# Scores on x as loaded, y copied across partitions, and separate result banks at the end of an attention kernel

## The diff under test

The scores read `raw`, x as it was loaded, in place of the normalised `g`: the mean adds the same to all scores of a column, which the softmax drops, and rstd goes onto y (onto the weights for the first group). `acc` is no longer preloaded: the first group adds z to `raw`. The lower half of partitions now holds pixels 0 to 4607 and the upper the rest, so that a load is contiguous per partition; x of the first image comes in five pieces in place of three, and the weights come behind it. `make_yv` makes half of y per group of partitions in two row groups, with v split over both; the other half of y is copied across partitions by DMA. In the last ten chunks the lower and upper rows of the second product write banks of their own, and `add_low_z` adds the lower one. Of the statistics, the deviation from the mean comes from a matmul with identity minus the mean matrix. Lines removed that stand in the kernel above are partly left out of this diff.

```diff
-LOAD = 3
+LOADS = ((0, 2), (2, 4), (4, 6), (6, 8), (8, 9))
 LOW_LAG = 10
 UP_LAG = LOW_LAG + 1
+V_AT, V_STEP, Y_AT = 192, 192, 256
...
         def _(sp):
...
+            for k, (j0, j1) in enumerate(LOADS):
+                sp.dma_start(raw[0:C, j0:j1, :], x_halves[0, 0, :, j0:j1, :]).then_inc(x0_loaded[k], 16)
             def load_group(batch, t, parity):
...
             load_group(0, 0, 0)
+            sp.dma_start(narrow_sb[:, :], narrow_weights).then_inc(narrow_loaded, 16)
             load_group(0, 1, 1)
+            def copy_y(t):
+                parity = t % 2
+                sp.wait_ge(yv_read, 2 * t + 1)
+                for h in range(2):
+                    own, other = slice(h * C, (h + 1) * C), slice((1 - h) * C, (2 - h) * C)
+                    sp.dma_start(y[other, parity, OWN:GM], y[own, parity, 0:OWN]).then_inc(y_copied[parity], 16)
             def load_stage(n):
...
                                  acc[h * C:(h + 1) * C, j, :]).then_inc(out_stored[j], 16)
...
+            def load_raw(j):
+                sp.wait_ge(scores_made, UNITS * SWAP + G * j + G)
                 for h in range(2):
-                    sp.dma_start(acc[h * C:(h + 1) * C, j, :], x_halves[1, h, :, j, :]).then_inc(acc_loaded[j], 16)
+                    sp.dma_start(raw[h * C:(h + 1) * C, j, :], x_halves[1, h, :, j, :]).then_inc(raw_loaded[j], 16)
             def turn(t):
                 if t + 2 < TG:
-                    sp.wait_ge(v_full, t + 1)
-                    sp.wait_ge(y_full, t + 1)
+                    sp.wait_ge(row0_full, t + 1)
+                    sp.wait_ge(row1_full, t + 1)
+                    sp.wait_ge(first_v_full, 1)
                     load_group((t + 2) // GROUPS, t + 2, t % 2)
                 if t == SWAP - 1:
-                    for n in range(NCH + 1):
+                    for n in range(NCH):
                         if n:
                             sp.wait_ge(bn_taken, NCH + n)
                         load_stage(n)
...
+                        if n == PREPARE + 1:
+                            copy_y(t + 1)
                 for j in range(NCH):
+                    if t == SWAP:
+                        load_raw(j)
+                    if j == PREPARE and t < TG - 1 and t != SWAP - 1:
+                        copy_y(t + 1)
                     if GROUPS <= t < GROUPS + 2:
                         c = NCH * t + j - ADD_LAG
                         if c // NCH == SWAP:
                             store(c)
-                        if c >= 1 and (c - 1) // NCH == SWAP:
-                            reload(c - 1)
             turns(turn)
...
                 if b == 0:
...
+                    if t == GROUPS:
+                        pe.wait_ge(raw_loaded[j], 32)
                     if t == 0 and j == 0:
-                        pe.wait_ge(yv_read, 2)
+                        pe.wait_ge(yv_read, 1)
                     if t and j == 0:
-                        pe.wait_ge(yv_read, 2 * t + 2)
+                        pe.wait_ge(yv_read, 2 * t + 1)
+                        pe.wait_ge(y_copied[t % 2], 32 * ((t + 1) // 2))
                 for r in range(2):
                     rows = slice(r * C, (r + 1) * C)
                     for half in range(2):
+                        m0 = (b * P + half * C + r * OWN) % GM
                         last = nc.tensor.matmul(
                             ring[half * C:(half + 1) * C, place_in, r * HALF:(r + 1) * HALF],
-                            y[rows, t % 2, b, half * C:(half + 1) * C], g[rows, j, :], start=True, stop=True)
+                            y[rows, t % 2, m0:m0 + C], raw[rows, j, :], start=True, stop=True)
                 last.then_inc(scores_made, 1)
...
                     last = nc.tensor.matmul(
-                        z_place(c)[h * C:(h + 1) * C, :], v_scaled[rows, group % 2, j, b, :],
+                        z_place(c, row)[h * C:(h + 1) * C, :], v_scaled[rows, group % 2, j, b, :],
                         probs[rows, c % SLOTS, b, h * HALF:(h + 1) * HALF], start=first, stop=final)
...
                         n = low - TAIL
-                        if n < 2 * RING:
-                            held = filled[len(filled) - RING + n // 2]
+                        if n < RING:
+                            held = filled[len(filled) - RING + n]
                             pe.wait_ge(probs_made, UNITS * held[1] + held[2] + 1)
                         else:
-                            pe.wait_ge(added, low - 2 * RING + 1)
+                            pe.wait_ge(added, low - RING + 1)
                 for b in range(G):
                     if has_low:
-                        last = second_product(0, low, b, b == 0, False)
+                        last = second_product(0, low, b, b == 0, low >= TAIL and b == G - 1)
                     if has_up:
-                        if b == 0:
+                        if b == 0 and up < TAIL:
                             pe.wait_ge(z_done, NCH * t + j - LOW_LAG)
-                        last = second_product(1, up, b, False, b == G - 1)
+                        last = second_product(1, up, b, up >= TAIL and b == 0, b == G - 1)
                     if b == G - 2:
                         between()
                 last.then_inc(z_done, 1)
...
+            def make_first_yv():
+                pe.wait_ge(group0_ready, 1)
+                pe.wait_ge(first_weights_made, 1)
+                last_of_row = [None, None]
+                for half in range(2):
+                    for r in range(2):
+                        rows = slice(r * C, (r + 1) * C)
+                        m0 = (half + r) % 2 * OWN
+                        last_of_row[r] = nc.tensor.matmul(
+                            ring[half * C:(half + 1) * C, 0, r * HALF:r * HALF + OWN],
+                            first_weights[rows, 0:C], x_group[rows, 0, m0:m0 + OWN], start=True, stop=True)
+                last_of_row[0].then_inc(row0_full, 1)
+                last_of_row[1].then_inc(row1_full, 1)
                 for b in range(G):
                     for half in range(2):
                         m0 = b * P + half * C
...
+                        last = nc.tensor.matmul(ring[half * C:(half + 1) * C, 1, b * C:(b + 1) * C],
+                                                x_group[0:C, 0, m0:m0 + C], first_weights[0:C, C:2 * C],
+                                                start=True, stop=True)
+                last.then_inc(first_v_full, 1)
+            def make_yv(t, place_in):
+                parity = t % 2
+                pe.wait_ge(group_ready, t)
+                for b in (0, 2, 1):
+                    r = b // 2
+                    rows = slice(r * C, (r + 1) * C)
+                    for half in range(2):
+                        m0 = b * P + half * C
+                        last = nc.tensor.matmul(
+                            ring[half * C:(half + 1) * C, place_in, V_AT + b * V_STEP:V_AT + b * V_STEP + C],
+                            x_group[rows, parity, m0:m0 + C], WX_T[rows, :], start=True, stop=True)
+                last_of_row = [None, None]
+                for half in range(2):
+                    for r in range(2):
+                        rows = slice(r * C, (r + 1) * C)
+                        m0 = half * OWN + r * OWN // 2
+                        at = r * HALF + Y_AT
+                        last_of_row[r] = nc.tensor.matmul(
+                            ring[half * C:(half + 1) * C, place_in, at:at + OWN // 2],
+                            A_T[rows, :], x_group[rows, parity, m0:m0 + OWN // 2], start=True, stop=True)
+                last_of_row[0].then_inc(row0_full, 1)
+                last_of_row[1].then_inc(row1_full, 1)
+            def make_means(batch, place_in):
+                stat = half_stat[:, batch, 0:1]
+                nc.tensor.matmul(ring[:, place_in, HALF:HALF + 1], norm_spread_sb, stat, start=True, stop=True
+                                 ).then_inc(spread_full, 1)
+                nc.tensor.matmul(ring[:, place_in, 0:1], norm_mean_sb, stat, start=True, stop=True
+                                 ).then_inc(mean_full, 1)
+            def make_variance(batch, place_in):
+                nc.tensor.matmul(ring[:, place_in, HALF:HALF + 1], norm_mean_sb, second[:, batch:batch + 1],
+                                 start=True, stop=True).then_inc(variance_full, 1)
+            pe.wait_ge(wide_loaded, 16)
+            pe.wait_ge(half_stat_made, 1)
+            make_means(0, 2)
+            pe.wait_ge(second_made, 1)
+            make_variance(0, 2)
+            pe.wait_ge(narrow_loaded, 16)
+            nc.tensor.matmul(ring[:, 1, 0:C], phi2_sb, theta2_sb[:, 0:C], start=True, stop=True)
+            nc.tensor.matmul(ring[:, 1, C:2 * C], theta2_sb, W_T_sb, start=True, stop=True)
+            nc.tensor.matmul(ring[:, 1, 2 * C:3 * C], theta_b_wide, W_T_sb, start=True, stop=True)
+            nc.tensor.matmul(ring[:, 1, 3 * C:3 * C + 1], theta2_sb, phi_b, start=True, stop=True
```

(185 more changed lines are left out.)

11 lines of the change are left out of this document (removed).

## The program it belongs to

```python
h = _gn(x)                                        # (v - mean) / sqrt(var + eps), per group
xt = conv1x1(h, theta_w, theta_b)...transpose(0, 2, 1)   # [B, N, C]
y = conv1x1(h, phi_w, phi_b).reshape(B, Cc, N)
scores = jnp.einsum('bnc,bcm->bnm', xt, y)
attn = jax.nn.softmax(scores, axis=1)             # over n, for each m
z = jnp.einsum('bnm,bmc->bnc', attn, xt)
out = x + conv1x1(z..., W_w, W_b)
```

## Baseline

| | before |
|---|---|
| time, median of 3 runs | 2314.55 us |
| profiled execution | 2315.22 us |
| its span | 2313.4 us |
| PE busy | 2278.1 us (98%) |
| DVE busy | 1914.0 us (83%) |
| ACT busy | 1485.5 us (64%) |
| POOL busy | 275.2 us (12%) |
| granted TensorE clock, mean | 0.998 |
| chain that ended last, PE | 93% |

### Profiler output for the unedited kernel

How to read it: one execution, slowest core, us unless ns; L and a number is a source line. 1 busy time by engine, 2 the same in 40 slices (tenths; PEclk the granted TensorE clock), 3 DMA queues, 4 the chain that set the end, 5 groups by cost and what they waited for, 6 DMA issues and landing times.

```text
span 2313.4 us, 49420 instructions
## 1 busy us (share of the span) xinstructions
PE 2278.1 (98%) x21520; PEld 1268.4 (55%) x21520; DVE 1914.0 (83%) x2166; ACT 1485.5 (64%) x2642; POOL 275.2 (12%) x214
## 2 busy tenths in 40 slices
PE   5999999999999999999999999999999999999999
PEld 1355555555555555555445555555555555555554
DVE  7888888888888888889878888888888888888884
ACT  5666666666666666666656666666666666666662
POOL 3100011000100010001410001000100011000100
PEclk9999999999999999999999999999999999999999
DMA  2000000000000000001130000000000000000001
GB/s 58 5 5 5 8 5 5 5 8 5 5 5 9 5 5 5 5 13 46 41 86 5 8 5 5 5 8 5 5 5 5 8 5 5 5 8 5 1 1 42
DMA packets 16426, 26.95 MB, mean 12 GB/s; under 512 B 3105, under 2 KB 9265, under 8 KB 16209
## 3 DMA queue, kind: packets, MB, share of 16 engines
q1 hardware_dynamic: 15504, 22.43, 3.7%
q10 hardware_dynamic: 624, 1.18, 0.2%
q0 software_dynamic: 80, 0.18, 0.0%
HBM read 19.06 MB, written 4.72 MB: 10 GB/s over the span
## 4 chain that ended last, share of the span: by engine, by line
PE 93%; issue 3%; DVE 1%; POOL 1%; DMA 0%; ACT 0%; SPq 0%; POOLq 0%
PE ring L273 46%; PE zbank L282 45%; PE ring L282 1%; POOL g L561 1%; DVE neg_max L475 1%; PE ring L326 1%; DMA acc<-x 0%; ACT probs L395 0%; PE ring L329 0%; POOL v_scaled L583 0%; DVE bn L515 0%; SPq L186 0%; PE ring L335 0%; DVE acc L467 0%; DVE y L438 0%
## 5 line engine op out<-in xcount | busy, mean ns | idle before, releaser
L395 ACT ACTIVATE probs<-ring,neg_max 128x1024 f32<-128x1024 f32 x1296 | 1433.5, 1111 | 790.1 <-DVE neg_max L475 790.1
L475 DVE TENSOR_REDUCE neg_max<-ring 128x1 f32<-128x1024 f32 x1296 | 1510.2, 1218 | 75.7 <-PE ring L273 74.7
L273 PE MATMUL ring<-g,y 64*64 64x512 f32 x10368 | 1342.1, 591 | 6.8 <-ACT probs L395 5.0
L282 PE MATMUL zbank<-probs,v_scaled 64*64 64x512 f32 x10128 | 1329.1, 590 | 5.6 <-POOL v_scaled L583 5.6
L273 PEld LDWEIGHTS ring<-g,y 64*64 64x64 f32 x10368 | 621.6, 133 | 528.6 <-issue 264.9
L282 PEld LDWEIGHTS zbank<-probs,v_scaled 64*64 64x64 f32 x10128 | 632.1, 133 | 457.7 <-issue 259.3
L470 DVE TENSOR_TENSOR acc<-zbank,acc 128x512 f32<-128x512 f32 x413 | 285.5, 691 | 245.2 <-PE zbank L282 242.9
L583 POOL TENSOR_TENSOR v_scaled<-v,factor 128x192 f32<-128x192 f32 x144 | 161.8, 1151 | 1953.9 <-DVE factor L500 1953.9
L395 ACT ACTIVATION_READ_ACCUMULATOR probs<-ring,neg_max 128x1 f32 x1296 | 252.3, 195 | 0.0
L561 POOL TENSOR_SCALAR x_group<-x_group,mean,rstd 128x384 f32<-128x384 f32 x47 | 77.3, 1645 | 6.7 <-DVE rstd L443 6.7
L450 DVE TENSOR_SCALAR y<-ring,made_weights 128x384 f32<-128x384 f32 x48 | 29.7, 618 | 28.3 <-PE ring L329 28.2
(11 more groups left out here) (47 smaller groups left out, 97.1 us busy)
## 6 DMA issues: line engine op xcount, KB each, us to landing
x_group<-x SPq DMA_DIRECT2D x96, 96.0 KB, 2.5
stage<-x SPq DMA_DIRECT2D x36, 128.0 KB, 2.7
out<-acc SPq DMA_DIRECT2D x36, 128.0 KB, 2.3
acc<-x SPq DMA_DIRECT2D x18, 128.0 KB, 2.7
acc<-x SPq DMA_DIRECT2D x3, 384.0 KB, 10.0
acc<-x ACTq DMA_DIRECT2D x3, 384.0 KB, 8.6
v_scaled<-narrow_weights POOLq DMA_DIRECT2D x1, 112.2 KB, 6.6
wide_sb<-wide_weights POOLq DMA_DIRECT2D x1, 64.5 KB, 8.6
```

The lines of the kernel that those rows point to most:

```text
L273: last = nc.tensor.matmul(ring[half * C:(half + 1) * C, place_in, r * HALF:(r + 1) * HALF], y[rows, t % 2, b, half * C:(half + 1) * C], g[ ...
L282: last = nc.tensor.matmul(z_place(c)[h * C:(h + 1) * C, :], v_scaled[rows, group % 2, j, b, :], probs[rows, c % SLOTS, b, h * HALF:(h + 1) ...
L395: nc.scalar.activation(probs[:, (NCH * t + j) % SLOTS, b, :], ring[:, slot("scores", t, k), :], ACT.Exp, bias=neg_max[:, t % 2, k:k + 1], ...
L475: nc.vector.tensor_reduce(neg_max[:, t % 2, k:k + 1], ring[:, slot("scores", t, k), :], AX.X, ALU.max, negate=True).then_inc(max_taken, 1)
```

## Timing with the edit

The edit saved 1.1% of the run time.

The kernel after takes 2288.86 us (median of 5 runs, 2288.32 to 2289.34) against 2314.55 us before: a ratio of 0.989, 95% interval 0.9879 to 0.9901.

What follows compares the result with a forecast made beforehand. TensorE's score and second-product matmuls were taken to set the pace after the first ten chunks. Sum: 2314.5 - 3 - 5.6 - 5 - 2.5 = 2298.4 us; predicted 2298.5 us, between 2291 and 2305.

Steps and rivals of the forecast that it cites:

- all four places of the gain: Where gains were forecast: start 3 us, swap of batches 5.6 us, y and v work 5 us, end 2.5 us.
- the y and v blocks: 47 groups, each 0.24 + 0.30 us of TensorE; streaming 224 columns instead of 384 saves 0.1 us each: 5 us.
- the swap of images: TensorE waits once for v_scaled while GpSimd normalises nine chunks of g; that work goes, saving 5.6 us.
- The deduction for the weight loads: In each y and v block, ten weight loads instead of eight take some gain back; no separate size given.
- The start: Before the first scores: shorter statistics, mean and v paths, shorter y matmul, weights' traffic moved behind x; 3 us.
- the named parts: At the start: statistics 0.8 us, mean subtraction 0.49 us less about 0.2 us for scaling weights, v wait 0.28 us.
- The end: Second product's last chunks: two banks end the upper rows' wait, 0.28 us in about 9 chunks, 2.5 us.
- The way to a slower time: Weight loads bind the short matmuls: y and v blocks take 0.9 us, giving back 17 us: 2316 us; slower 0.02.

## Looking back

### Why the prediction was right in direction and wrong in size

The kernel became 25.7 us faster (2314.55 to 2288.86 us); 16 us were forecast, with a range that ended at 2291 us. The direction and all four places of the gain were right. Two terms of the sum were mis-sized by much, and both lie in the middle of the kernel, where 10.6 us were forecast and the trace gained 19.7 us: 11.0 in the y and v blocks and 8.7 at the swap of images.

**The main cause: the y and v block.** The block's matmuls run on two row groups of TensorE, the halves of its rows that partitions 0 to 63 (lower) and 64 to 127 (upper) feed. The forecast took a block's cost as 0.54 us, the sum of its rows in the chain, saw that the busier row group would stream 224 columns instead of 384, and took a gain of 0.1 us for each of 47, since ten weight loads instead of eight were to take some back. This is the step that failed: the gain was 0.25 us. The deduction for the weight loads had no row behind it; 0.54 us in proportion to the forecast's own columns would have given 0.22.

In the trace before, blocks start 47.00 us apart and the 18 stretches between them take 46.35, so a block cost 0.65 us. y ran on the upper row group alone, in two passes of 0.32 us, while v and second products on the lower one hid part of it in the chain's rows. In the kernel after, half of y is copied instead of computed, and y and v are spread over both row groups; blocks start 46.75 us apart and cost 0.40 us. With the whole block of the kernel after put on one row group, and nothing else changed, it took 2301.9 us: 13.0 us of the gain were gone, at 47.03 us between blocks and 0.68 us a block. With v on the lower group and y on the upper it took 2286.84 us, at 46.70 us and 0.35 us. That is the placing of the kernel before, with half of y's columns: halving y on its row group made the block short, and the spread that the kernel after adds cost 2.0 us against it. The four block costs, 0.65, 0.40, 0.68 and 0.35 us, are those of the busier row group (0.64, 0.39, 0.67 and 0.35, from 0.32 us for a pass of 384 columns, in proportion 0.08 for 96, and 0.058 for 64). The Trainium skill, page "TensorEngine Tiling (Array Packing)", section Key Properties, says that tiles of the array operate independently and can load weights and multiply in parallel; these runs agree for the two row groups, by the four numbers above. That the copy of y would not be waited for was right: TensorE has no wait for it.

**The swap of images.** The forecast counted TensorE's one wait for the scaled v, 5.6 us. The 48 passes after it cost 3.1 us more, at a granted clock of 0.51, the 1.2 GHz level. With GpSimd's scaling of v put ahead of its last three normalisations in the kernel before, it took 2306.8 us instead of 2314.89: 8.1 us, and the slow stretch was gone with the wait; between the same two blocks around the swap the traces differ by 8.7 us. The step that failed is that a wait of TensorE was priced by its own length. The Trainium skill, page "TensorE: Matmul & The Clock Gate", section "HAM oscillation", says that idle gaps of the engine put its clock back to the slow state; the trace agrees here, 0.51 behind a gap of 5.6 us.

**The start.** 3 us were forecast, of which the named parts give 1.4, and 3.85 gained. The forecast had the statistics end 0.8 us earlier, for the smaller last piece of the load; they end 2.4 us earlier (15.74 to 13.31 us), and the last piece is not what they waited for: VectorE's last wait for a load ends at 10.23 us, with the third piece of five, and the last five statistics run without a gap. From their end to the first scores 1.3 us went. What the contiguous loads, the five pieces and the weights moved behind x each gave is open.

**The end.** 2.5 us were forecast, 2.72 gained: the last ten chunks ran on in 25.77 us, without the 0.28 us that a chunk lost before when the upper rows waited for the lower ones' bank. The added VectorE addition did not show.

**The way to a slower time** was that the ten weight loads of the new block would bind it at 0.9 us. They did not: with the same ten loads the block cost 0.35, 0.40 or 0.68 us, by its placing alone. No row showed the 0.9 us, and the 2316 us worked out from it still held the 5 us that the same blocks were to gain.

Together: 3.85 at the start, 8.7 at the swap, 11.0 in the blocks and 2.72 at the end make the 26.3 us between the two spans. The blocks' share is what is left of the middle's 19.73 us; 45 distances that are 0.25 us shorter make about as much.

### What to carry to other kernels

Where 64-row matmuls run on two row groups, add up what each group streams, every pass counted, and price a short block by the distance between its recurrences less the work between them: the rows of the chain hide whatever the other group covers. Take columns off the busier group first, and put the longer product on the emptier one. When TensorE stands still for some microseconds (5.6 here), look at the granted clock and the duration of the matmuls behind the wait, and count both.

### What was not expected of the hardware

The row groups do not keep step. In the kernel before, a second product on the lower group started at 1227.56 us while y's second pass on the upper one had yet to start at 1227.74. From the first score matmul of a group of columns, on the lower row group, to the one that signals its first unit, on the upper, 0.44 us pass in the third group, 0.67 in the fourth and 0.94 from the fifth to the swap: the lower row group got 0.5 us ahead and no further. Until then its scores came 46.7 us apart, the upper one's 47.00; what stops the lead is open. An uneven block is thus paid by the busier group alone, and the chain of waits, which follows one engine, cannot show it.
